# Rotary halves exchanged by DMA in the last tiles, and low parts moved between engines and stages

## What was changed

In the local layers the first four tiles are projected twice as before. The last four are projected once, into a bank of their own; the rotary pairs now lie on neighbouring partitions (weights, gains and tables are laid out so), VectorE makes the sine product of the same bank first, and two DMAs copy its even partitions to the odd ones of a second buffer and the odd ones to the even. GpSimd (tiles 4 and 5) or VectorE (tiles 6 and 7, whose cosine product stays in the PSUM bank) subtracts it. The first two scores wait for tiles 6 and 7. The exchanged weights shrink from 1024 to 512 columns, so the split has eight pieces instead of ten. The shift products stand at the start of the layer, with three warming products instead of eight. GpSimd's order in the layer changes, and so does TensorE's. In the experts' stage ten low parts instead of six are VectorE's; four low weight pieces instead of ten run beside the experts, two in the norm behind them and two in the norm behind the state-space layer.

```diff
@@ -962,7 +962,7 @@
 H_BANKS = (6, 7, 0, 1)
-LOW_ON_VECTOR = (3, 11, 19, 27, 29, 31)
+LOW_ON_VECTOR = (1, 5, 10, 14, 18, 21, 24, 27, 29, 31)
@@ -980,7 +980,8 @@
-SPLIT_BESIDE = range(2, 2 + 3 * 10, 3)
+SPLIT_BESIDE = range(2, 2 + 3 * 8, 3)
+LOWS_BESIDE = 4
@@ -1229,7 +1230,7 @@
                         low_part(x - 1)
-                    if x - 2 in SPLIT_BESIDE:
+                    if x - 2 in SPLIT_BESIDE[:LOWS_BESIDE]:
                         l, n = divmod(SPLIT_BESIDE.index(x - 2), L_PIECES)
@@ -1237,6 +1238,8 @@
                                                    op0=ALU.mult, op1=ALU.add).then_inc(norm.y, 1)
+                for n in range(L_PIECES - 4, L_PIECES - 2):
+                    c.local[1].low(dve, n)
                 norm.vector(dve, NORM_FFN0, resid)
@@ -1635,6 +1638,8 @@
                     nc.vector.tensor_tensor(resid[p], resid[p], o_ps[p], ALU.add).then_inc(c.norm.y, 1)
+                for n in range(L_PIECES - 2, L_PIECES):
+                    c.local[1].low(dve, n)
                 c.norm.vector(dve, NORM_SS, resid)
@@ -1650,11 +1655,11 @@
-L_SPLIT = 5 * INNER
+L_SPLIT = 4 * INNER
 HX_SCALE = 2.0 ** 4
...
 L_PIECES = L_SPLIT // T
-L_COLS = 4 * INNER + INNER + NT * P + 2 * HID + 3 * P + 13
+L_COLS = L_SPLIT + NT * P + 2 * HID + 3 * P + 13
@@ -1681,7 +1686,7 @@
-        at += INNER * q + 2 * INNER * half
+        at += 2 * INNER + 2 * P * q if half else INNER * q
         return self.parts[:, :, at:at + n]
@@ -1720,6 +1725,9 @@
 PROJECTIONS = ((0, 0), (0, 1), (1, 0), (1, 1), (0, 2), (0, 3), (1, 2), (1, 3))
+BY_TWO = 4
+ALONE_BANKS = (0, 2, 1, 3)
+ADD_ON_VECTOR = (6, 7)
@@ -1749,6 +1757,7 @@
         th = [ph.sb(f"l_halves{k}", [P, 2, T]) for k in range(TH)]
+        exchanged = [ph.sb(f"l_exchanged{k}", [P, T]) for k in range(2 * NT - BY_TWO)]
         ssq, rq_rows = ph.sb("l_ss_q", [P, T]), ph.sb("l_rq_rows", [P, T])
@@ -1782,6 +1791,7 @@
+        exchange_here = [ph.sem(f"p5_exchanged{k}") for k in range(2 * NT - BY_TWO)]
         stored = c.stored
@@ -1790,11 +1800,25 @@
             return PROJECTIONS.index((q, mm))
...
+        def bank_of(i):
+            return bank[2 * (i % 2)] if i < BY_TWO else bank[ALONE_BANKS[i - BY_TWO]]
...
+        def summed(l, i):
+            q, mm = PROJECTIONS[i]
+            return k_summed if q else q_summed, NT * l + mm + 1
...
                 for l in range(DEPTH):
+                    for k in range(2 * NT - BY_TWO):
+                        i = BY_TWO + k
+                        sp.wait_ge(sines, (2 * NT - BY_TWO) * l + k + 1)
+                        if l:
+                            sp.wait_ge(*summed(l - 1, i))
+                        for n in range(2):
+                            sp.dma_start(exchanged[k][n:P:2], th[i % TH][1 - n:P:2, 1]).then_inc(exchange_here[k], 16)
                     for j in range(NT):
@@ -1831,21 +1855,24 @@
                             pool.wait_ge(k_done, NT * l + mm - 1)
-                        nc.gpsimd.tensor_tensor(tsum[mm % 2][:] if q else qf[:, mm], th[i % TH][:, 0], th[i % TH][:, 1],
-                                                ALU.add).then_inc(k_summed if q else q_summed, 1)
+                        to = tsum[mm % 2][:] if q else qf[:, mm]
+                        if i < BY_TWO:
+                            nc.gpsimd.tensor_tensor(to, th[i % TH][:, 0], th[i % TH][:, 1], ALU.add).then_inc(k_summed if q else q_summed, 1)
+                        else:
+                            pool.wait_ge(exchange_here[i - BY_TWO], 32 * (l + 1))
+                            nc.gpsimd.tensor_tensor(to, th[i % TH][:, 0], exchanged[i - BY_TWO][:], ALU.subtract).then_inc(k_summed if q else q_summed, 1)
...
-                    for i in range(5):
+                    for i in range(4):
                         add_halves(i)
                     normalise_keys(0)
+                    normalise_keys(1)
+                    add_halves(4)
                     add_halves(5)
-                    normalise_keys(1)
-                    add_halves(6)
-                    add_halves(7)
                     normalise_keys(2)
@@ -1874,9 +1901,12 @@
                         if i >= 2:
-                            pe.wait_ge(halves, 2 * NT * l + i - 1)
-                        for half in range(2):
-                            last = multiply(bank[2 * (i % 2) + half], w.columns(q, half, P * mm, P), hx_parts, parts)
+                            pe.wait_ge(halves, 2 * NT * l + (i - 1 if i < BY_TWO else (3, 4, 3, 4)[i - BY_TWO]))
+                        if i < BY_TWO:
+                            for half in range(2):
+                                last = multiply(bank[2 * (i % 2) + half], w.columns(q, half, P * mm, P), hx_parts, parts)
+                        else:
+                            last = multiply(bank_of(i), w.columns(q, 0, P * mm, P), hx_parts, parts)
                         if 2 in parts:
@@ -1902,7 +1932,7 @@
                             pe.wait_ge(v_copied, NT * l + j - 1)
-                        multiply(v_bank[j % 2], hx_parts[:, :, P * j:P * j + P], w.parts[:, :, 4 * INNER:]).then_inc(v_ready, 1)
+                        multiply(v_bank[j % 2], hx_parts[:, :, P * j:P * j + P], w.parts[:, :, 3 * INNER:]).then_inc(v_ready, 1)
@@ -1910,7 +1940,8 @@
                         if u < 2:
-                            pe.wait_ge(halves, 2 * NT * l + 2 * NT - 1 + u)
+                            pe.wait_ge(halves, 2 * NT * l + 5 + u)
+                            pe.wait_ge(*summed(l, 6 + u))
                         else:
@@ -2011,8 +2042,9 @@
                         pe.wait_ge(gated, 2 * CHUNKS)
-                    keep_warm(8, bank[6][:, 0:3 * P])
                     pe.wait_ge(w.here, 16)
+                    shift_biases()
+                    keep_warm(3, bank[6][:, 0:3 * P])
                     pe.wait_ge(set_up, 2)
@@ -2022,19 +2054,18 @@
                         project(i, range(2, 3))
-                    shift_biases()
                     project(2)
...
                     project(5)
+                    project(6)
                     pe.wait_ge(biases, 2 * l + 2)
                     values(0)
-                    project(6)
                     query_norms()
+                    project(7)
                     values(1)
-                    project(7)
                     key_norms(2)
@@ -2093,7 +2124,7 @@
                             act.wait_ge(k_ss, NT * l + mm - 1)
-                        nc.scalar.activation((sq_k[mm % 2] if q else sq_q[mm])[:], bank[2 * (i % 2)], ACT.Square).then_inc(squared, 1)
+                        nc.scalar.activation((sq_k[mm % 2] if q else sq_q[mm])[:], bank_of(i), ACT.Square).then_inc(squared, 1)
@@ -2186,16 +2217,26 @@
                         if i >= TH:
-                            before, mm = PROJECTIONS[i - TH]
-                            if before:
-                                dve.wait_ge(k_summed, NT * l + mm + 1)
-                            else:
-                                dve.wait_ge(q_summed, NT * l + mm + 1)
-                        nc.vector.scalar_tensor_tensor(out=th[i % TH][:, 1], in0=bank[2 * (i % 2) + 1], scalar=w.vec[:, 2 * q + 1:2 * q + 2],
-                                                       in1=consts.tables[:, 2 * q + 1], op0=ALU.mult, op1=ALU.mult)
-                        dve.wait_ge(squared, 2 * NT * l + i + 1)
-                        nc.vector.scalar_tensor_tensor(out=th[i % TH][:, 0], in0=bank[2 * (i % 2)], scalar=w.vec[:, 2 * q:2 * q + 1],
-                                                       in1=consts.tables[:, 2 * q], op0=ALU.mult, op1=ALU.mult).then_inc(halves, 1)
+                            dve.wait_ge(*summed(l, i - TH))
+                        gain = w.vec[:, 2 * q:2 * q + 1]
+                        if i < BY_TWO:
+                            nc.vector.scalar_tensor_tensor(out=th[i % TH][:, 1], in0=bank[2 * (i % 2) + 1], scalar=w.vec[:, 2 * q + 1:2 * q + 2],
+                                                           in1=consts.tables[:, 2 * q + 1], op0=ALU.mult, op1=ALU.mult)
+                            dve.wait_ge(squared, 2 * NT * l + i + 1)
+                        else:
+                            dve.wait_ge(squared, 2 * NT * l + i + 1)
+                            nc.vector.scalar_tensor_tensor(out=th[i % TH][:, 1], in0=bank_of(i), scalar=gain, in1=consts.tables[:, 2 * q + 1],
+                                                           op0=ALU.mult, op1=ALU.mult).then_inc(sines, 1)
+                        to = bank_of(i) if i in ADD_ON_VECTOR else th[i % TH][:, 0]
+                        nc.vector.scalar_tensor_tensor(out=to, in0=bank_of(i), scalar=gain, in1=consts.tables[:, 2 * q],
+                                                       op0=ALU.mult, op1=ALU.mult).then_inc(halves, 1)
...
+                    def add_halves(i):
+                        q, mm = PROJECTIONS[i]
+                        dve.wait_ge(halves, 2 * NT * l + i + 1)
```

(25 more changed lines are left out.)

## The program it belongs to

```python
# experts, 512 tokens, E = 32, hidden 128
h = relu(einsum('bsd,edh->bseh', x2, keys))
moe_out = einsum('bseh,ehd,bse->bsd', h, values, gate)

# local layer, twice; 8 heads of 64, windows of 64
h = shift_token(x)
q, k, v = split(h @ wqkv, 3)                  # 128 x 1536 weights
q = l2norm(q) * qs
k = l2norm(k) * ksc
q = q * cos * scale + rotate_half(q) * sin * scale
k = k * cos / scale + rotate_half(k) * sin / scale    # rotate_half: [-x2, x1]
o = local_attention(q, k, v)                  # masked softmax over this window and the one before
x = x + o @ wo
h = layernorm(shift_token(x)) * lg + lb
a, g = split(h @ w1 + b1, 2)
x = x + (a * gelu(g)) @ w2 + b2
```

## Baseline

| | |
|---|---|
| measured time, median of 3 | 374.44 us (374.12 to 417.89) |
| time of the profiled execution | 373.53 us |
| its span, the slowest core (core 1) | 371.7 us |
| spans of the cores | 369.0 to 371.7 us, granted clock 0.994 to 0.999 |
| busy: TensorE, VectorE, ScalarE, GpSimd | 342.0, 244.1, 207.4, 137.5 us |
| experts, 165.5 to 207.9 us: busy TensorE, VectorE, ScalarE, GpSimd | 40.49, 36.30, 26.25, 34.61 us |
| first projections and norms of local layer 1, 250.5 to 270.5: the same | 19.49, 15.15, 9.75, 12.34 us |
| the same of local layer 2, 307.7 to 327.6 | 19.41, 15.30, 9.43, 11.27 us |
| VectorE idle in the norm behind the experts, and in the one behind the state-space layer | 2.59 us each |
| first maximum of the scores starts, layers 1 and 2 | 271.50 and 328.63 us |

### Its profile

The page is one execution under the profiler, slowest core; times in us unless marked ns, Lnnn a source line. Parts: engine busy times, 40 slices in busy tenths (PEclk is TensorE's granted clock), DMA queues, the critical chain, the costliest instruction groups (busy, mean ns, idle before and its releaser), DMA issues. The chain is left out here.

```text
span 371.7 us, 5894 instructions; the slowest of 8 cores (369.0 to 371.7 us)
## 1 busy us (share of the span) xinstructions
PE 342.0 (92%) x2110; PEld 170.0 (46%) x2110; DVE 244.1 (66%) x486; ACT 207.4 (56%) x463; POOL 137.5 (37%) x140
## 2 busy tenths in 40 slices
PE   5988789999999999799999899789999999999995
PEld 3554222333233324443343566455356765356763
DVE  0599896887476442479898447827668647768642
ACT  2761243463564676376666377332698472598463
POOL 5067535354200000008998102205765202855400
PEclk9999999999999999999999999899999999999999
DMA  6585990000000000566865000000130000120000
GB/s 160 166 219 117 314 301 18 1 0 3 2 0 0 1 2 0 167 206 227 288 229 184 0 2 1 2 0 0 30 71 4 2 1 0 30 65 8 3 2 28
DMA packets 9893, 26.52 MB, mean 71 GB/s; under 512 B 1596, under 2 KB 5180, under 8 KB 9084
## 3 DMA queue, kind: packets, MB, share of 16 engines
q1 hardware_dynamic: 9720, 26.01, 23.8%
q10 hardware_dynamic: 144, 0.13, 0.1%
HBM read 22.01 MB, written 2.95 MB: 67 GB/s over the span
## 5 line engine op out<-in xcount | busy, mean ns | idle before, releaser
L792 ACT ACTIVATE probs<-psum 128x512 f32<-128x512 f32 x64 | 37.6, 596 | 39.6 <-PE psum L612 34.7
L882 DVE TENSOR_REDUCE row_max<-psum 128x1 f32<-128x512 f32 x64 | 40.9, 683 | 11.8 <-PE psum L592 11.5
L1051 POOL TENSOR_TENSOR hidden_parts<-hidden_gated,hidden_parts 128x512 f16<-128x512 f32 x26 | 34.6, 1362 | 20.1 <-ACT hidden_parts L1135 20.1
L2125 ACT ACTIVATE l_probs<-psum,l_negmax,l_rq 128x128 f32<-128x128 f32 x64 | 28.4, 458 | 5.5 <-DVE l_negmax L2223 5.5
L1135 ACT ACTIVATE hidden_parts<-hidden_gated 128x512 f16<-128x512 f32 x32 | 19.5, 625 | 13.4 <-DVE hidden_gated L1228 12.0
L503 POOL TENSOR_TENSOR rot<-turned_halves 128x512 f32<-128x512 f32 x16 | 20.4, 1296 | 16.6 <-DVE turned_halves L876 16.6
L509 POOL TENSOR_TENSOR rot_lo<-rot,rot_hi 128x512 f16<-128x512 f32 x16 | 18.3, 1155 | 18.2 <-ACT rot_hi L785 18.2
L1820 POOL TENSOR_TENSOR l_probs<-l_probs,l_prob_inverse 128x256 f32<-128x256 f32 x32 | 18.9, 612 | 16.6 <-DVE l_prob_inverse L2228 16.6
L610 PE MATMUL psum<-rot_hi,angle_hi 128*128 128x512 f16 x64 | 24.6, 385 | 0.0
L611 PE MATMUL psum<-rot_lo,angle_hi 128*128 128x512 f16 x64 | 24.3, 379 | 0.0
L612 PE MATMUL psum<-rot_hi,angle_lo 128*128 128x512 f16 x64 | 24.3, 379 | 0.0
(11 more groups left out here) (349 smaller groups left out, 827.3 us busy)
## 6 DMA issues: line engine op xcount, KB each, us to landing
values<-gate_rows SPq DMA_DIRECT2D x10, 512.0 KB, 7.0
l_weights<-in_l_weights SPq DMA_DIRECT2D x2, 2075.5 KB, 12.9
keys<-in_keys SPq DMA_DIRECT2D x1, 2048.0 KB, 12.8
values<-in_values SPq DMA_DIRECT2D x1, 2048.0 KB, 19.5
values<-values SPq DMA_DIRECT2D x14, 128.0 KB, 2.3
l_consts<-in_l_consts SPq DMA_DIRECT2D x1, 1104.0 KB, 7.5
ss_weights<-in_ss_weights SPq DMA_DIRECT2D x1, 949.0 KB, 6.5
q_slots<-values SPq DMA_DIRECT2D x6, 128.0 KB, 4.2
```

Source lines behind the costliest of these rows:

```text
L792: nc.scalar.activation(probs[(4 * t + j) % 3][:, 2 * pair + rr], score_banks(t, j, pair)[rr], ACT.Exp, scale=SCALE).then_inc(exped, 1)
L882: nc.vector.tensor_reduce(row_max[:, k, pair, rr:rr + 1], rough_banks(u, k)[rr], AX_X, ALU.max).then_inc(maxed, 1)
L1051: nc.gpsimd.tensor_tensor(hg_parts[x % (BEHIND + 1)][:, 1], hg[x % BEHIND][:], hg_parts[x % (BEHIND + 1)][:, 0], ALU.subtract).then_inc(po ...
L2125: last = nc.scalar.activation(probs[u % 2][:, slot], score[u % 2][n][:, P * e:P * e + P], ACT.Exp, bias=negmax[u % 2][:, slot:slot + 1], s ...
```

## On the chip

Change in run time: +1.5%.

| | before | after |
|---|---|---|
| measured, median | 374.84 us (4 runs) | 379.56 us (378.75 to 381.56, 4 runs) |
| ratio to before | | 1.0149, 95% interval 1.0119 to 1.018 |
| profiled execution: span of the slowest core | 371.7 us | 376.6 us |
| busy TensorE, VectorE, ScalarE, GpSimd | 342.0, 244.1, 207.4, 137.5 | 336.3, 245.8, 207.6, 125.8 |

A forecast was written before the change was run, and what follows sets the result against it. TensorE's work, with VectorE and GpSimd close, bounds the experts; VectorE and ScalarE hold the local scores. 374.4 - 1.5 (experts) + 0.6 (two local layers) = 373.5, stated as 373.2 us for a possible extra experts' gain; range 370.6 to 375.6.

The forecast's parts named there:

- Less work for GpSimd and VectorE gives the experts 1.5 us: Experts' stage: both engines end earlier, TensorE keeps its work; of about 1.9 us idle time, 1.5 us comes back.
- The four pieces behind the norms cost nothing: Norms behind the experts and state-space layer: low weight pieces, about 1.4 us each pair, fall into waits of 2.59 us.
- all that matters in the experts' stage is VectorE, GpSimd and TensorE: Experts' stage, 42.4 us: only TensorE (busy 40.5), VectorE (36.3) and GpSimd (34.6) were reckoned, with nothing for ScalarE.
- The exchange by DMA and the new start together delay the first maximum by 0.3 us in each layer: Local layers: last key tiles wait for the exchange, shift products precede projections; +0.3 us per layer, 0.6 in all.
- 0.2 us for a first maximum at 271.7 us instead of 271.50: Local layer: sine tile passes two DMAs landing after 2.2 to 2.9 us, so the first maximum starts at about 271.7.
- the query norms, forecast 1 us earlier: Local layers: earlier projection products bring the norms ahead of the first scores about 1 us forward.
- The way to slower that the prediction named, an exchange 1.5 us longer: Rival, local layers: strided 64-partition transfers take 1.5 us more and both layers wait, giving 376.5 us; no chance of its own.
- The shift products at the start cost 0.3 us: Start of each local layer: shift products now stand ahead of the projections and add about 0.3 us.
- Twelve fewer products in a layer only shorten it: Each local layer: TensorE loses twelve products, 2.6 us, with later scores waiting for VectorE and ScalarE; no clock loss counted.

## Review

### Why the prediction was wrong

The forecast was 373.2 us, between 370.6 and 375.6, with a small gain; measured were 379.56 us, 1.5% more than before. The main cause is one wait: layer 2's first weight piece is asked of ScalarE three experts earlier, before its 1.8 MB transfer has landed. With the pieces drawn forward like that and nothing else changed, the kernel before took 378.27 us instead of 374.25.

- **Less work for GpSimd and VectorE gives the experts 1.5 us.** The mechanism was right and stands under the loss; the size was somewhat less. Changed cores whose wait was 1.3 to 1.8 us end the experts 47.4 to 47.9 us behind the gates, where 48.7 was usual before. With ten low parts on VectorE and four low weight pieces behind the norms, and all else as before, the cores without a wait took 47.65 to 48.45 us and the kernel 373.45 us, 0.3% less. The four pieces behind the norms cost nothing, as forecast: from the end of the experts to the norm ahead of layer 1 it was 40.16 to 40.66 us in that run and 40.16 to 40.58 before.
- **The step that failed: all that matters in the experts' stage is VectorE, GpSimd and TensorE.** Nothing was reckoned for ScalarE, which has slack by busy time (26.25 of 42.4 us). The count of pieces went from ten to eight, and with it the piece that needs the second weight transfer went from expert 17 to expert 14. On the slowest core ScalarE stood 5.5 us in front of it until 188.43 us, the transfer having been issued at 172.71 and taken 15.7; the rounding of the hidden tiles stood behind it, GpSimd waited 5.90 us, and the experts took 54.03 us instead of 48.73. With that piece (and the three behind it) put back three experts, the changed kernel took 376.33 us instead of 379.56. The kernel before already showed the edge: there two cores had waited 2.2 and 2.5 us for the same transfer, while core 1, from which the prediction's rows come, had waited for nothing. The Trainium skill says on the page "PSUM — Partial Sum Buffer", section "Engine vs sequencer instructions", that the queues of ScalarE, VectorE and GpSimd are strictly first in, first out; the timeline agrees, with two hidden tiles rounded only behind the late weight piece, from 188.97 us.
  On the two slowest cores the stall also took the clock with it: TensorE was busy for 0.84 of 4 us, then its granted clock was 0.57 for 4 us on core 1. Of two cores that waited 4.4 and 4.5 us, the one whose clock fell took 52.17 us for the experts and the other 51.03.
- **The exchange by DMA and the new start together delay the first maximum by 0.3 us in each layer.** In size nearly right, where the clock held: 0.36 us in layer 1 and 0.07 in layer 2 on the slowest core. Its own parts, 0.2 us for a first maximum at 271.7 us instead of 271.50 and 0.3 for the shift products, would make 0.5, and it counted 0.3. What lies behind the 0.36: the query norms, forecast 1 us earlier less the 0.3 of the start, are turned 0.68 us earlier in layer 1, and from there to the first maximum it is 2.56 us instead of 1.52, because VectorE first subtracts two exchanged tiles. The strided transfers landed after 2.1 us in the median, 2.7 at most, and VectorE stood idle for 0.73 us ahead of the last subtraction. The way to slower that the prediction named, an exchange 1.5 us longer, did not happen.
- **The shift products at the start cost 0.3 us.** That term was mis-sized. Where the clock held, the new start cost 0.5 us in layer 1 and 0.2 in layer 2. On half of the cores the clock was at its lower level through most of the first twelve projections, which took 3.9 to 4.4 us instead of 2.75, behind an idle gap of 1.43 us and twelve products of one column in place of five of the eight warming products. With the old start put back (eight warming products first, the shift products in a later gap), the late piece put back and warming products in the later gaps, the kernel took 372.5 us, 0.45% less than the kernel before, and the first maximum came 22.85 us behind the norm on all cores, before the change 23.0. So with all its DMAs in place the exchange does not keep the local layers from being a little faster than before.
  The Trainium skill, page "TensorE: Matmul & The Clock Gate", section "Wait — 56ns, not 53.3ns?", gives 426.7 ns from start to start for 512 columns at the lower clock and 215.7 at the higher. The trace of before agrees with the second: twelve products in 2.75 us, the last counted at 0.379, are 0.2155 us each.
- **Twelve fewer products in a layer only shorten it.** This step failed too, and no term stood for it: with fewer products TensorE's clock no longer held everywhere. In the first projections and norms of layer 1 TensorE was busy for 16.3 of 20 us, where it had been for 19.5, and for 2.27 of the 4 us ahead of the scores; then the granted clock was 0.58 for 4 us on the slowest core, two key-norm products took 2.08 us instead of 1.12, and from the first to the third maximum it took 5.17 us instead of 3.98. On another core, with the same 2.27 us, the clock held in that layer and fell in the next. With the late piece put back, eighteen warming products in the gaps of each layer took the kernel from 376.33 to 375.0 us (0.4% by the ratios, 1.6 us), and brought the 3.98 us back everywhere.

On the slowest core the terms add up. Its gates were ready 2.06 us earlier, mostly by when a small load landed, and that has nothing to do with the change (over the cores they lay between 156.7 and 159.4 us before and between 156.8 and 159.0 after); the experts took 5.30 us more, the state-space layer 0.41 less (there the granted clock had been 0.89 from 224 to 240 us before, and was 1.00 after), local layer 1 1.7 more (0.36 to the first maximum, 1.19 in the scores, 0.11 after) and layer 2 with the end 0.4: 4.9 us, the difference of the spans. The clock falls in other places on other cores, so the second loss is spread over all of them. What is not settled is what a shorter exchange would bring: a kernel without the DMAs was not tried. Nor was the old start tried without the warming products.

### What to carry to other kernels

When a list of pieces that is spread over a loop gets shorter, look which iteration now asks first for each buffer, and compare that with the landing of its transfer on all cores: an in-order engine with slack by busy time turns one early request into a stall of the whole pipeline. Products taken off TensorE can be the ones that kept its clock; read the granted clock of the next stretches on all cores, and fill the new gaps or keep the old warming. Take the longest core's stretches, not one core's, when a wait depends on memory traffic.

### What the hardware showed

- The same transfer of the weights (1819.5 KB) took 11.5 to 15.7 us on the eight cores of one execution, and ScalarE's wait for it was 1.3 to 5.5 us.
- The granted clock fell on some cores and not on others with the same busy time ahead: 2.27 of 4 us on cores 1 and 4 ahead of the scores of layer 1, then 0.58 and 1.00; in the experts, behind stalls of 4.4 and 4.5 us for ScalarE, it fell to 0.66 over 4 us on core 4 and stayed at 1.00 on core 7.
- Behind an idle gap of 1.43 us, twelve products of one column and three warming products the clock was 0.57 and 0.58 in the next 4 us on core 1 and fell on three others, and stayed at 1.00 on four.
- DMAs that read 64 partitions at a stride of two and write 64 others landed in 1.9 to 2.7 us, as the contiguous ones of the same size before (2.2 to 2.9).
